# Cross attention: softmax sums spread by two transfers through memory in place of a TensorE product

### What is the reference?

```python
def cross(query, value, wq, bq, wk, bk, wv, bv, wo, bo):      # query [16, 56, 128], value [16, 1500, 128]
    q, k, v = heads(query @ wq.T + bq), heads(value @ wk.T + bk), heads(value @ wv.T + bv)
    scores = jnp.einsum('bhqd,bhkd->bhqk', q, k) / jnp.sqrt(8.0)
    attn = jax.nn.softmax(scores, axis=-1)
    ctx = jnp.einsum('bhqk,bhkd->bhqd', attn, v)
    return merge(ctx) @ wo.T + bo
```

### What does the change do?

ScalarE's copy now lays the sums out by the side of the pair first. SyncE, right behind the key stack's twelve transfers, stores the four rows of sums to memory, each twice, waits for that, and loads them spread over the 128 rows, 112 columns wide: 16 stretches of 448 bytes, 8 copies of each. VectorE waits for the load, takes one reciprocal, and scales with it, both in slot 5. The next batch's weighted sums wait for ScalarE's copy in place of the reciprocals. The last batch still spreads its sums on TensorE, in two products of 112 columns that add up. The constants grow by 128 columns.

```diff
--- before.py
+++ after.py
@@ -75,7 +75,9 @@
     row = np.arange(128)
     ident = np.eye(128)
     head = (row[:, None] // DH == np.arange(H)[None, :]) * 1.0
-    den = (row[:, None] == 32 * (row[None, :] // 32) + 16) * 1.0
+    side = np.where(row[None, :] % 32 < 16, row[None, :] % 32 // 8, row[None, :] % 32 // 24)
+    own_sum = row[:, None] == 32 * (row[None, :] // 32) + 16
+    den = np.concatenate([(own_sum & (side == e)) * 1.0 for e in range(2)], axis=1)
     quarter = (row[:, None] // DH % 4 == np.arange(4)[None, :]) * 1.0
     block = np.where(row[:, None] % BLOCK // CD == np.arange(BLOCK)[None, :] // CD, 0.0, OFF_BLOCK)
     before = np.broadcast_to((np.arange(E)[None, :] < np.arange(E)[:, None]) * 1.0, (128, E, E)).reshape(128, -1)
@@ -108,6 +110,7 @@
 
         PS = ctx.enter_context(nc.psum_tensor("PS", [128, 8, 512], F32))
         slots = nc.dram_tensor("slots", (SLOTS, WIDTH), F32, kind="Internal").ap()
+        sums = nc.dram_tensor("sums", (4, 2, 4 * N), F32, kind="Internal").ap()
         parts = nc.dram_tensor("parts", (2 * 128 * PAIRS + SLOTS, D), F32, kind="Internal").ap()
 
 
@@ -952,7 +955,7 @@
             MAX_PLACES = [(2, 0, 2), (0, 0, 0), (1, 2, 0), (1, 0, 0), (0, 1, 0), (1, 0, 1),
                           (1, 0, 0), (1, 0, 0), (1, 0, 0), (2, 1, 1), (0, 0, 1), (0, 1, 1)]
             KEY_SLOTS, VALUE_SLOTS, TURN_SLOTS = [3, 5, 7], [1, 2, 4], [3, 8]
-            SUMS_SLOT, DEN_SLOT, INVERT_SLOTS, SCALE_SLOT, OUT_SLOT = 1, 2, [3, 4], 4, 8
+            SUMS_SLOT, INVERT_SLOT, SCALE_SLOT, OUT_SLOT = 1, 5, 5, 8
             RING, QUAD, WEIGH_SLOTS = 6, 4, [0, 5, 9]
             HALF_TILES = [slice(0, -(-HALF // 128)), slice(-(-HALF // 128), QT7)]
             HALF_ROWS = HALF_TILES[0].stop
@@ -1017,7 +1020,8 @@
             ones_row = P[:, :, :].rearrange("p a n -> p (a n)")[0:1, 0:S]
             neg_rows = sb2("neg_rows", [HALF_ROWS, 2, 2, 128], F32R)
             heads_sum = sb2("heads_sum", [128, 4 * N])
-            heads_inverse = sb2("heads_inverse", [128, 4 * N])
+            sums_spread = sb2("sums_spread", [128, 2 * N])
+            heads_inverse = sb2("heads_inverse", [128, 2 * N])
             heads_out2 = sb2("heads_out2", [128, 4, 2, PITCH])
 
 
@@ -1135,6 +1139,8 @@
             p_ready = sem("p_ready")
             o_copied = sem("o_copied")
             den_done = sem("den_done")
+            sums_stored = sem("sums_stored")
+            sums_loaded = sem("sums_loaded")
             den_inverted = sem("den_inverted")
             o_scaled = sem("o_scaled")
             out_done = sem("out_done")
@@ -1150,7 +1156,7 @@
             FIRST_KEY_BANKS = [MISC, SPARE, MISC]
             REST = [slice(2 * PITCH, 8 * PITCH), slice(8 * PITCH, B * PITCH)]
             OSUM = PS[:, 6, 0:4 * N]
-            DEN = PS[:, 6, 4 * N:8 * N]
+            DEN = PS[:, 6, 4 * N:6 * N]
             OUT2 = bank("out", 0)[:, 0:D]
 
             with nc.Block() as block:
@@ -1197,9 +1203,21 @@
                     sp.wait_ge(q_rest, 1)
                     load_copies(slice(2, B), copies_loaded)
 
+                    def spread_sums(b):
+
+                        sp.wait_ge(o_copied, b + 1)
+                        sp.dma_start(sums, heads_sum[16:128:32, :].unsqueeze(1).broadcast_to([4, 2, 4 * N])
+                                     ).then_inc(sums_stored, 16)
+                        sp.wait_ge(sums_stored, 16 * (b + 1))
+                        by_side = sums.rearrange("k c (e n) -> (k c e) n", e=2).unsqueeze(1).broadcast_to([16, 8, 2 * N])
+                        sp.dma_start(sums_spread[:, :], by_side).then_inc(sums_loaded, 16)
+
                     def period(b, j, u):
                         if exists(b + 1, B):
                             load_stack(b + 1, 1 - j)
+                        if later(b, 1):
+                            spread_sums(b - 1)
+                        if exists(b + 1, B):
                             load_shift(b + 1, 1 - j, 0)
                         if exists(b + 3, B):
                             sp.wait_ge(v_projected, KC * (b + 2))
@@ -1379,7 +1397,8 @@
                     def copy_sums(b):
                         act.wait_ge(pv_done, KT * (b + 1))
                         act.wait_ge(o_scaled, b + 1)
-                        nc.scalar.copy(heads_sum[:, :], OSUM).then_inc(o_copied, 1)
+                        by_side = heads_sum[:, :].rearrange("p (e r n) -> p r e n", r=2, e=2)
+                        nc.scalar.copy(by_side, OSUM.rearrange("p (r e n) -> p r e n", r=2, e=2)).then_inc(o_copied, 1)
 
                     for a in range(2):
                         negate_rows(0, 0, 0, a)
@@ -1504,19 +1523,22 @@
                                 if n == HALF_TILES[a].stop * KC - 1:
                                     join_max(b, a)
 
-                    def invert(b, a):
-                        half = slice(2 * N * a, 2 * N * a + 2 * N)
-                        dve.wait_ge(den_done, b + 1)
-                        nc.vector.reciprocal(heads_inverse[:, half], DEN[:, half]).then_inc(den_inverted, 1)
+                    def invert(b):
+                        last = isinstance(b, int) and b == B - 1
+                        dve.wait_ge(*(den_done, 1) if last else (sums_loaded, 16 * (b + 1)))
+                        nc.vector.reciprocal(heads_inverse[:, :], DEN if last else sums_spread[:, :]).then_inc(den_inverted, 1)
 
                     def scale_heads(b, j, u):
-                        dve.wait_ge(den_inverted, 2 * b + 2)
+                        dve.wait_ge(den_inverted, b + 1)
                         if j == 0 and later(b, 2):
                             dve.wait_ge(out_done, u)
                         if isinstance(b, int) and b < 2:
                             dve.wait_ge(pads_cleared, 1)
-                        by_part = [t[:, :].rearrange("p (a n) -> p a n", n=N) for t in (heads_inverse, heads_sum)]
-                        nc.vector.tensor_tensor(heads_out2[:, :, j, 0:N], *by_part, ALU.mult).then_inc(o_scaled, 1)
+                        both_sides = [128, 2, 2, N]
+                        nc.vector.tensor_tensor(heads_out2[:, :, j, 0:N].rearrange("p (r e) n -> p r e n", e=2),
+                                                heads_sum[:, :].rearrange("p (e r n) -> p r e n", r=2, e=2),
+                                                heads_inverse[:, :].rearrange("p (r n) -> p r n", r=2).unsqueeze(2)
+                                                .broadcast_to(both_sides), ALU.mult).then_inc(o_scaled, 1)
 
                     def residual(u):
                         dve.wait_ge(out_done, u + 1)
@@ -1655,7 +1677,7 @@
                             copy_turned(1)
                             ids = C["ids"].rearrange("p (k a) -> p k a", k=2)
                             nc.vector.tensor_copy(slot_rows[:, :, :, D + 1].bitcast(U32), ids)
-                        if t == SCALE_SLOT:
+                        if t == SCALE_SLOT - 1:
                             route(0)
 
                     dve.wait_ge(wk_split, 1)
@@ -1673,8 +1695,8 @@
                                 c = VALUE_SLOTS.index(t)
                                 read_values(dve, b + 1, 1 - j, c, bank("value", c))
                             if later(b, 1):
-                                if t in INVERT_SLOTS:
-                                    invert(b - 1, INVERT_SLOTS.index(t))
+                                if t == INVERT_SLOT:
+                                    invert(b - 1)
                                 if t == SCALE_SLOT:
                                     scale_heads(b - 1, 1 - j, u if j == 1 else u - 1)
                                 if t == OUT_SLOT and j == 0:
@@ -1692,8 +1714,7 @@
                                 last_period(t)
 
                     pipelined(dve, period, B)
-                    for a in range(2):
-                        invert(B - 1, a)
+                    invert(B - 1)
                     scale_heads(B - 1, 1, PAIRS - 1)
                     residual(PAIRS - 1)
 
@@ -1844,7 +1865,7 @@
                         pe.wait_ge(p_ready, KT * b + t + 1)
                         if t == 0:
                             if later(b, 1):
-                                pe.wait_ge(den_inverted, 2 * b)
+                                pe.wait_ge(o_copied, b)
                             pe.wait_ge(v_ready, KC * (b + 1))
                         for r in range(2):
                             for k in range(4):
@@ -1855,11 +1876,13 @@
                                                         skip_group_check=True)
                         last.then_inc(pv_done, 1)
 
-                    def denominators(b):
-
-                        pe.wait_ge(o_copied, b + 1)
-                        nc.tensor.matmul(DEN, C["den"], heads_sum[:, :], start=True, stop=True
-                                         ).then_inc(den_done, 1)
+                    def last_denominators():
+
+                        pe.wait_ge(o_copied, B)
+                        for e in range(2):
```

(7 more changed lines are left out.)

### What does the profiler show before the change?

One profiled execution on the slowest core, in us unless ns is written; L12 is line 12 of the kernel. 1 busy time (PEld: TensorE's weight loads), 2 busy tenths in 40 slices (PEclk: granted clock), 3 DMA queues, 4 the chain that ended last, 5 costly groups with the idle time before them and its releaser, 6 DMA issues.

```text
span 563.6 us, 17063 instructions
## 1 busy us (share of the span) xinstructions
PE 510.6 (91%) x6481; PEld 427.9 (76%) x6481; DVE 395.5 (70%) x809; ACT 322.2 (57%) x500; POOL 286.2 (51%) x212
## 2 busy tenths in 40 slices
PE   2699998789999999999999999999999885999991
PEld 1466665367888888888888888888888783899991
DVE  4867578866777877878778788778787783434552
ACT  2466575236667667576576575665766562036760
POOL 4495426564774673664745737637552016523331
PEclk9989999879999999999999999999999997799996
DMA  6009004497755746638547467385374337411103
GB/s 251 1 2 322 27 3 101 80 189 173 166 148 129 164 110 163 144 91 189 119 112 164 128 145 163 86 188 128 91 166 95 73 115 271 163 50 50 48 24 121
DMA packets 30976, 69.77 MB, mean 124 GB/s; under 512 B 15148, under 2 KB 19372, under 8 KB 30852
## 3 DMA queue, kind: packets, MB, share of 16 engines
q1 hardware_dynamic: 29752, 66.77, 47.7%
q0 software_dynamic: 1184, 2.44, 1.2%
HBM read 27.88 MB, written 7.82 MB: 63 GB/s over the span
## 4 chain that ended last, share of the span: by engine, by line
PE 66%; SPq 4%; DVE 4%; DMA 3%; ACT 2%; issue 2%; POOL 2%; ACTq 0%; POOLq 0%
PE PS L1812 14%; PE PS L1836 14%; PE PS L1852 14%; PE PS L1999 7%; PE PS L255 5%; PE PS L2013 3%; PE PS L1865 2%; PE PS L1866 2%; PE PS L1867 2%; ACT k_full L269 2%; SPq L1169 1%; PE PS L1873 1%; SPq L1176 1%; PE PS L1861 1%; DVE chunk_max L1488 1%
## 5 line engine op out<-in xcount | busy, mean ns | idle before, releaser
L1488 DVE TENSOR_REDUCE chunk_max<-PS 128x1 f32<-128x500 f32 x336 | 212.4, 672 | 56.4 <-PE PS L1812 56.3
L1376 ACT ACTIVATE P<-PS 125x896 f32<-125x896 f32 x192 | 171.3, 914 | 127.0 <-PE PS L1836 124.8
L1812 PE MATMUL PS<-k_hi,q_block_hi 128*128 128x500 f32 x336 | 131.0, 439 | 4.7 <-DVE chunk_max L1488 2.6
L278 POOL TENSOR_TENSOR k_lo<-k_full,k_hi 128x500 fp32r<-128x500 f32 x48 | 60.5, 1263 | 132.2 <-ACT k_full L269 129.3
L1836 PE MATMUL PS<-q_stack,k_stack 97*125 97x224 f32 x768 | 121.4, 282 | 1.4 <-ACT P L1376 1.2
L1836 PEld LDWEIGHTS PS<-q_stack,k_stack 97*125 97x125 f32 x768 | 109.5, 191 | 15.2 <-ACT P L1376 5.4
L1852 PE MATMUL PS<-P,values 125*32 125x112 f32 x3072 | 83.8, 261 | 0.8 <-issue 0.7
L1852 PEld LDWEIGHTS PS<-P,values 125*32 125x32 f32 x3072 | 72.0, 110 | 15.4 <-issue 9.9
L1812 PEld LDWEIGHTS PS<-k_hi,q_block_hi 128*128 128x128 f32 x336 | 61.8, 194 | 24.4 <-DVE chunk_max L1488 12.3
L255 PE MATMUL PS<-mats,ctxT 128*125 128x128 f32 x384 | 50.9, 277 | 0.0
L255 PEld LDWEIGHTS PS<-mats,ctxT 128*125 128x125 f32 x384 | 48.0, 192 | 1.3 <-issue 0.7
(11 more groups left out here) (205 smaller groups left out, 705.0 us busy)
## 6 DMA issues: line engine op xcount, KB each, us to landing
k_stack<-k_hi SPq DMA_DIRECT2D x128, 187.5 KB, 4.5
ctxT<-ctx_in SPq DMA_DIRECT2D x16, 750.0 KB, 4.3
k_stack<-k_lo SPq DMA_DIRECT2D x64, 187.5 KB, 4.5
slots<-slots_in SPq DMA_DIRECT2D x1, 4615.0 KB
experts<-wgu_in SPq DMA_DIRECT2D x8, 512.0 KB, 6.1
experts<-wd_in SPq DMA_DIRECT2D x8, 256.0 KB, 6.9
q_stack<-neg_rows SPq DMA_DIRECT2D x112, 0.5 KB, 1.7
tokens<-slots SPq DMA_DIRECT2D x21, 65.0 KB, 1.9
```

The source lines that it names most:

```text
L278: nc.gpsimd.tensor_tensor(k_lo[:, j, k], k_full[:, k], k_hi[:, j, k].bitcast(F32), ALU.subtract).then_inc(k_lo_ready, 1)
L1376: nc.scalar.activation(P[:, t % RING, :].rearrange("p (a n) -> p a n", a=2), PS[0:KR, 2 * (t % 2):2 * (t % 2) + 2, 0:HALF], ACT.Exp).then_ ...
L1488: nc.vector.tensor_reduce(out=chunk_max[:, n // KC, n % KC:n % KC + 1], in_=PS[:, max_bank(b, n), 0:KW], axis=AX.X, op=ALU.max).then_inc(m ...
L1812: nc.tensor.matmul(PS[:, max_bank(b, n), 0:KW], q_block_hi[:, j, 128 * t:128 * t + 128], k_hi[:, j, KW * c:KW * c + KW], start=True, stop= ...
```

### How long did it take before?

| | |
|---|---|
| time, median of 3 runs | 568.8 us (566.9 to 569.77) |
| span of the profiled execution (no separate time is given for it) | 563.6 us |
| TensorE busy | 510.6 us (91%) |
| VectorE busy | 395.5 us (70%) |
| ScalarE busy | 322.2 us (57%) |
| GpSimd busy | 286.2 us (51%) |
| 298 to 319 us, within the loop: TensorE, VectorE, ScalarE busy | 20.93, 16.22, 13.21 us |
| granted TensorE clock in that stretch | 1.00 |
| chain that ended last: TensorE, DMA queue of SyncE, VectorE | 66%, 4%, 4% |

### What was predicted before the run?

TensorE was taken to bound the cross attention loop: a 1.8 us wait less 0.54 us saved, about 1.2 us in 14 batches, is 17 us; less 0.84 us at the end, 16 us slower: 584 us, range 565 to 594.

### What happened to the run time?

The kernel now needs 4.3% more time.

The changed kernel took 592.45 us (591.01 to 593.31), the kernel before 569.25 us (566.9 to 569.77) beside it: a ratio of 1.0428, 95% interval 1.0398 to 1.0458. It is 23.2 us slower. The profiled executions point the same way: the span went from 563.6 to 588.9 us, by 25.3 us.

The account below looks back on a forecast made before the run.

Parts of the forecast that it names:

- The store queues behind the key stack's twelve transfers: SyncE's queue: the store, issued after the twelve transfers, should not land before their last, at 308.9 us; only then the load.
- The load takes 1.9 us and VectorE waits nearly 3 us: Slot 5: load lands in 1.9 us, sums in place about 310.9 us; VectorE, there near 308, waits nearly 3 us.
- TensorE then waits about 1.8 us for the third key product: Cross attention loop: third key product, ready near 311.0 us, waits about 1.8 us for slot 5's second maximum, read near 312.8.
- The spreading product gives back its 0.54 us in each batch: Cross attention loop: TensorE has hardly any idle time, so dropping the product in 15 of 16 batches saves its full 0.54 us.
- the alternative: Rival, faster by over 0.5%, chance 0.2: store passes the key stack's backlog, TensorE keeps 0.54 us a batch, 560 us.
- 1.2 us more in each of 14 batches, 17 us: Loop batches with a key stack ahead of the store: net 1.8 - 0.54 = about 1.2 us more each, 17 us.
- One batch takes about 21 us: Loop of cross attention: one batch takes about 21 us, TensorE hardly idle in it, VectorE idle for over 4 us.
- One reciprocal fewer helps only at the end, 0.84 us: One of two 844 ns reciprocals goes from VectorE, which has slack in the loop; the end of attention gains 0.84 us.

### Why the time rose, and where the prediction was right and wrong

The main cause is one wait. In 14 batches VectorE stood 2.74 us (38.4 us in all) in slot 5 for the load of the spread sums, and TensorE then waited for a bank that VectorE had still to read. With the wait the kernel took 592.45 us, against 569.25 for the kernel before. With both transfers issued as they are but nothing of VectorE waiting for them it took 567.87 us, against 569.95 before in the same round. With the transfers left out it took 567.57, against 568.58. The transfers' traffic, SyncE's being held and the later context cost nothing measurable.

The forecast was 584 us within 565 to 594; 592.45 was measured. The direction and the mechanism held, but the loss was 23.2 us and not 16. Step by step:

- **The store queues behind the key stack's twelve transfers.** Right. The load could be issued 4.84 us after the store's issue, but 1.76 us after it in the one batch with no key stack ahead. With the store issued ahead of the last four stack transfers VectorE's wait fell to 13.2 us in all and the time to 574.8 us, 1.0093 of before.
- **The load takes 1.9 us and VectorE waits nearly 3 us.** Right: 2.1 us to landing, and a wait of 2.74 us in the mean. The forecast had the sums in place 14.9 us after the batch's first stack transfer; VectorE could start at 15.1. The estimate took the queue of the kernel before, and it held since the queue was the same.
- **TensorE then waits about 1.8 us for the third key product.** Right in kind: in one batch of the loop matmuls stood still 1.34 us there and weight loads 1.64 us. That product came 17.05 us after the batch's first stack transfer, 15.57 before: 1.48 us later.
- **The spreading product gives back its 0.54 us in each batch.** Wrong. Its removal alone left the time at 568.42 us against 568.58, a ratio of 1.0001 (0.998 to 1.0023). TensorE was taken to be the limit because it was busy 20.93 of 21 us. In slots 1 to 3 it is VectorE, which reads values and maxima almost without a gap (it waited 0.17 us in the 2.8 us ahead of the next key product); that product needs one of its banks and started 8.0 us after the batch's first stack transfer with the product and without it. The product had filled a wait. The Trainium skill, Trainium Kernel Development and Optimization, section Best Practices, says to judge the distance to roofline by weight loads and the share of peak FLOPs rather than by matmul busy time; here weight loads were busy 18.09 of those 21 us, so there was slack that 20.93 doesn't show.
- **What that error did to the forecast.** Nothing to the 1.2 us a batch: the wait of 1.8 us was counted from a start that had been moved forward by the same 0.54 us, so 1.8 - 0.54 is, but for rounding, only the time at which the bank was forecast to be free, 312.8 us, less the product's start before, 311.58. It did make the alternative wrong, by which a store that overtakes the queue gives 560 us. No store with a key stack ahead landed early, and with the wait gone altogether the kernel stood at 567.57 and 567.87 us.
- **1.2 us more in each of 14 batches, 17 us.** Too small; this is the term that left the forecast low. A batch took 23.90 us against 22.31, 1.59 us more, and 14 times that is 22.3 us. About 0.25 us of the missing 0.4 is the bank, free at 17.05 us after the first stack transfer and not at 16.8, since the store and the load each landed a little later than forecast. Another 0.1 us arises behind the third key product; its cause wasn't traced.
- **One batch takes about 21 us.** A misreading of the stretches that were looked at: it took 22.31 us. Nothing in the sum hung on it.
- **One reciprocal fewer helps only at the end, 0.84 us.** Near enough. At the end, from the start of the last spreading product to the scaling, the changed kernel took 497.20 - 495.57 = 1.63 us and the kernel before 472.05 - 469.76 = 2.29, so 0.66 us came back. In the loop it was worth little: with the wait gone the changed kernel stood at 0.9983 of before (0.9959 to 1.0008) without the transfers and at 0.9965 (0.9945 to 0.9985) with them, so product and reciprocal together gave at most some 3 us.

One step of the explanation made later fell too. Moving the reciprocal and the scaling of the changed kernel to slot 7 was expected to bring the time to 570 us; it took 581.63 us although the wait was gone, and 580.38 us without any transfers. Slot 7 is itself a costly place for 1.24 us of VectorE: TensorE waited 6.6 us for the scaled heads and 6.0 us for banks there, in the run without transfers. A store with nothing queued ahead of it wasn't tried; the runs in which nothing waits bound what it could bring, about 568 us. Dropping SyncE's wait between store and load wasn't tried: the load reads what the store writes.

### What carries over to other kernels?

Before a product is moved off a busy TensorE, ask what its next instruction waits for: if that is a bank which another engine frees, the product may have run in a gap and be worth nothing, as here. A round trip through memory behind a burst of transfers takes until the burst has landed and then the landing of the load, here 4.84 + 2.1 us from the store's issue (1.76 + 2.1 with no burst ahead). Lay that time beside the point at which an in-order engine will stop for it, and try the store ahead of a part of the bulk: ahead of the last four of twelve transfers it brought back about 17 of the 23 us. Moving the wait to a later slot also moves its work, so price the new place as well.

### What did the runs show of the hardware that wasn't expected?

VectorE's scaling of 224 columns, two inputs in SBUF, took 0.39 us in the kernel before and after. With the store issued ahead of the last four stack transfers the sums landed earlier, and it took 1.08 us in the median (0.391 to 1.249 over 16). It then fell onto one of GpSimd's subtractions, which in the kernel before and after it never did in the loop. Two batches of that run:

```profile
176.74 1.26 POOL L281 TENSOR_TENSOR k_lo<-k_full,k_hi 128x500 fp32r<-128x500 f32 x1 [1.90 <-ACT k_full L272]
177.82 0.42 DVE L1545 TENSOR_TENSOR heads_out<-heads_sum,heads_inverse 128x224 f32<-128x224 f32 x1
335.68 1.25 POOL L281 TENSOR_TENSOR k_lo<-k_full,k_hi 128x500 fp32r<-128x500 f32 x1 [1.91 <-ACT k_full L272]
336.01 1.18 DVE L1545 TENSOR_TENSOR heads_out<-heads_sum,heads_inverse 128x224 f32<-128x224 f32 x1
```

In the second it started at 336.01 and ended at 337.19, 0.26 us behind GpSimd's end at 336.93. In 11 of the 14 batches it took 1.00 to 1.25 us, and in each of them it ended 0.25 or 0.26 us behind GpSimd's end, however early it had started; where it started late, as in the first pair, it took 0.42 us or less. So GpSimd's end set its end. The Trainium skill, SBUF — State Buffer, section SBUF: two separate sides, describes one port pair shared by VectorE and GpSimd, which one of them holds for its whole instruction, for VectorE among others with two SBUF inputs against a GpSimd instruction that reads SBUF. This trace agrees in that the scaling never ended before GpSimd did, though it then needed 0.25 us more and not its full 0.39. In this run the stretched scaling, 1.18 - 0.39 = 0.79 us in the batch shown, is a likely part of the 6 us that remained: the third key product started 0.25 us late in most batches. In the two batches of the 13 overlapped ones that were hardly stretched the load landed late instead, with waits of 1.52 and 1.55 us. What the stretch costs wasn't isolated.

Also, the load of the sums, 2.1 us to landing behind an empty queue, took 3.5 us in the median behind the last four stack transfers (2.1 to 4.3).
